# Dense experts with tokens on partitions, mixed at the end by ScalarE and POOL, and Sinkhorn iterations with free steps at the absorptions

## Chip, cores, metric

The kernel runs on the 8 cores of one Trainium2 chip, one sequence of 512 tokens per core. Nothing is exchanged between the cores. The time of an execution is that of the slowest core in microseconds; the figure for a kernel is the median over its runs.

## The reference, cut to what matters

Two transformer layers on x of 8 x 512 x 128. What the change touches is the feed-forward part of the first layer: eight dense experts, all computed for every token, and a routing by 20 Sinkhorn iterations over all 4096 tokens and 8 experts. Two experts per token are picked by the routing plan `pi`, and weighted with its first two columns.

```python
x = x + attention(layernorm(x))
xf = layernorm(x)                              # 4096 x 128
la = -(xf @ gate_W.T) / 0.05
for _ in range(20):
    la = la - logsumexp(la, axis=-1, keepdims=True)
    la = la - logsumexp(la, axis=-2, keepdims=True)
pi = exp(la)
_, top_idx = top_k(pi, 2)
g = einsum('nd,efd->enf', xf, W_gate)          # E = 8, F = 512
u = einsum('nd,efd->enf', xf, W_up)
y = einsum('enf,edf->end', silu(g) * u, W_down)
for k in range(2):
    out = out + y[top_idx[:, k], n] * pi[:, k:k + 1]
x = x + out                                    # then a second layer, with latent attention
```

## The kernel before

A front stage computes the first attention. Every core does it for all eight sequences, since the iterations need the routing logits of all tokens; each core then runs the whole Sinkhorn plan by itself, but the experts only for its own 512 tokens. `gated_experts` (from line 751) is the stage of the change. After it come the norm of the next layer, the latent attention and the second feed-forward part.

The stage has 32 steps (`STEPS`), step n being quarter c = n % 4 of the 512 hidden columns of expert e = n // 4. In a step TensorE runs `widen` (line 788): six fp32r matmuls of 128x128 by 512 tokens into two of six PSUM banks, for gate and up. ScalarE takes the silu of the gate half (line 856), VectorE multiplies it with the up half into `product`, a ring of four (line 917), and three steps later (`LAG`) TensorE runs `narrow` (line 801): one fp32 matmul that adds the quarter to the expert's output in bank 6, output features on partitions and 512 tokens in the columns. An fp32 matmul shows in the trace as two. After the fourth quarter ScalarE copies the bank to `yT` in SBUF (`take`, line 848). `widen` of step n waits until the product of step n - 3 is done.

The outputs must be weighted per token, so they are turned: `turn` (line 809) makes four transposes into bank 7, and `mix` on VectorE (line 900) adds the turned output, times the token's weight, into the residual `XB` with four operations of 128x128. Expert i is mixed at step 23 + i or when it is ready, whichever is later; the last one or two come after the loop.

The Sinkhorn plan (`class Plan`, from line 607) shares the loop. One iteration runs guarded, ahead of it; the other 19 run one per step from step 0, each on VectorE ahead of the step's product (`dve_sums`, line 695, six small operations), with the column total over partitions as a small matmul on TensorE (`pe_total`, line 690), which stands in TensorE's queue behind `widen` of the next step and ahead of its `narrow`. Iterations come in spans of 5, 5, 5 and 4 (`SPANS`). At the end of a span the scales are absorbed into the logarithms: `act_absorb` (line 675) loads another activation table, takes two logarithms, and after VectorE's two subtractions (`dve_absorb`, line 716) an exponential; a second table load brings silu back. Before, that happens in steps 4, 9, 14 and 18, behind the silu or product of that step, and the next step's iteration waits for it. Each engine's queue is in program order, written out by hand, with semaphores between the engines.

From step 20 on VectorE takes the plan, picks the two experts per token (`pick`) and forms the weights `p.mix` (`weigh`). After the last mix come statistics, the reciprocal root and the norm's transposes (lines 931 to 942).

Of the kernel before, what the change touches and what calls it, by code (L numbers as in the profile page):

```python
# [24 lines left out]
P = 128  # L25
# [25 lines left out]
MIX_STEP = 23  # L51
UP_EARLY = 2
FIRST_STEP, PACE = 0, (1, 1)
# [553 lines left out]
class Plan:  # L607
# [8 lines left out]
    def __init__(self, p, spent):  # L616
# [16 lines left out]
        self.span_start = {int(n) - s: i for i, (n, s) in enumerate(zip(ends, self.SPANS))}  # L633

# [89 lines left out]
def top_two(p, c, la, e, tmp, framed, framed_value):  # L724
# [18 lines left out]
    def weigh():  # L743
        for k, out in enumerate((mix, place)):
            c.link(v.tensor_tensor(out[:], first[k][:], e[:, :, k:k + 1].to_broadcast(shape), ALU.mult))
        c.link(v.tensor_tensor(mix[:], mix[:], place[:], ALU.add))
# [4 lines left out]
def gated_experts(p, name, plan):  # L751
# [7 lines left out]
    yT, xn = p.Z[:].rearrange("p n d -> p (n d)").rearrange("p (e t) -> p e t", e=E0), p.x4  # L759
# [7 lines left out]
    S = {k: p.sem(f"{name}_{k}") for k in ("upped", "silued", "multiplied", "narrowed", "y_taken", "y_turned", "dve", "act",  # L767
                                        "var", "guess", "normed", "x_turned", "x_high", "framed", "mixed")}
    hooks = {}
    if plan:  # L770
        for i in range(plan.iterations):
            hooks.setdefault(min(FIRST_STEP + i * PACE[0] // PACE[1], STEPS - 1), []).append(i)
    TURN = 7

    mix_at = {}
    for i in range(E0):
        mix_at.setdefault(max(MIX_STEP + i, (i + 1) * FC + LAG), []).append(i)

    with nc.Block() as block:  # L779
# [7 lines left out]
        def _(pe):  # L787
# [13 lines left out]
            def narrow(n):  # L801

                e, c = n // FC, n % FC
                pe.wait_ge(S["multiplied"], n + 1)
                if c == 0 and e:
                    pe.wait_ge(S["y_taken"], e)
                nc.tensor.matmul(bank[Y][:, :], down[:, e, c, :], product[n % RING][:, :], start=(c == 0), stop=(c == FC - 1)).then_inc(S["narrowed"], 1)  # L807

            def turn(e):

                pe.wait_ge(S["y_taken"], e + 1)
                if e:
                    pe.wait_ge(S["mixed"], e)
                elif plan:
                    pe.wait_ge(plan.S["logged"], len(plan.SPANS))
                for t in range(TT):
                    last = nc.tensor.transpose(bank[TURN][:, t * P:(t + 1) * P], yT[:, e, t * P:(t + 1) * P], p.ident[:, :])
                last.then_inc(S["y_turned"], 1)

            for n in range(STEPS):  # L820
# [7 lines left out]
                for e in mix_at.get(n, ()):  # L828
                    turn(e)
            for i in hooks.get(STEPS - 1, ()):  # L830
                plan.pe_total(pe, plan.GUARDED + i)
            for n in range(STEPS - LAG, STEPS):
                narrow(n)
            for e in sum((es for n, es in mix_at.items() if n >= STEPS), []):
                turn(e)
            pe.wait_ge(S["normed"], 1)
            for t in range(TT):
                last = nc.tensor.transpose(bank[Y][:, t * P:(t + 1) * P], xn[:, t, :], p.ident[:, :])
# [3 lines left out]
        def _(act):  # L842
# [5 lines left out]
            def take(e):  # L848
                act.wait_ge(S["narrowed"], (e + 1) * FC)
                a(yT[:, e, :], bank[Y][:, :], ACT.Copy).then_inc(S["y_taken"], 1)  # L850

            for n in range(STEPS):
# [3 lines left out]
                a(silu[n % 2][:, :], bank[n % PAIRS_UP * 2][:, :], ACT.Silu).then_inc(S["silued"], 1)  # L856
                if n >= LAG and (n - LAG) % FC == FC - 1:
                    take(n // FC - 1)
                for i in hooks.get(n, ()):
                    if i in plan.span_end:  # L860
                        plan.act_absorb(act, plan.span_end[i])
                        if n < STEPS - 1:
                            act.preload_act_table_set("silu_and_others")
            take(E0 - 1)
# [3 lines left out]
            a(p.XT_parts["high"][:, :], bank[Y][:, :], ACT.Copy).then_inc(S["x_high"], 1)  # L868

        @block.gpsimd  # L870
        def _(pool):
# [3 lines left out]
            if plan:  # L875
                plan.pool_maxima(pool)
                for n in range(SPLIT_EARLY, 2 * E0):
                    p.split["low"](pool, n)

        @block.vector  # L880
        def _(dve):
# [18 lines left out]
            def mix(i):  # L900

                dve.wait_ge(S["y_turned"], i + 1)
                for t in range(TT):
                    last = v.scalar_tensor_tensor(out=p.XB[:, t, :], in0=bank[TURN][:, t * P:(t + 1) * P], scalar=p.mix[:, t, i:i + 1],  # L904
                                                  in1=p.XB[:, t, :], op0=ALU.mult, op1=ALU.add)
                last.then_inc(S["mixed"], 1)
                dve.wait_ge(S["mixed"], i + 1)

            for n in range(STEPS):
                for i in hooks.get(n, ()):  # L910
                    plan.dve_sums(chain, i)
                for i in mix_at.get(n - 1, ()):
                    mix(i)
# [4 lines left out]
                for i in hooks.get(n, ()):  # L918
                    if i in plan.span_end:
                        plan.dve_absorb(chain, plan.span_end[i])  # L920
                if n == MIX_STEP - 3:
                    take_plan()
                if MIX_STEP - 3 <= n < MIX_STEP - 3 + TOP:
                    pick(n - MIX_STEP + 3)
                if n == MIX_STEP - 1:
                    weigh()
            for i in mix_at.get(STEPS - 1, ()):
                mix(i)
            for i in sum((es for n, es in mix_at.items() if n >= STEPS), []):
                mix(i)  # L930
# [11 lines left out]
            v.tensor_tensor(p.XT_parts["low"][:, :], bank[Y][:, :], p.XT_parts["high"][:, :].bitcast(F32), ALU.subtract)  # L942
# [950 lines left out]
```

## Time and profile before

| | us |
|---|---|
| median of 3 runs | 348.41 (347.64 to 349.03) |
| the profiled execution | 349.68 |
| its span, on its slowest core (core 7) | 348.0 |
| spans of the eight cores | 337.8 to 348.0 |
| busy in the span: TensorE / VectorE / ScalarE / POOL | 255.7 / 223.1 / 127.6 / 65.2 |
| first product of the stage to the statistics of its norm (core 7) | 114.76 to 213.26 |

Busy times of the whole span say little here: the stages have different limits, and the stage of the change takes some 98 us of the 348.0. The times in the rows below are microseconds from the span's start, on core 7.

### The profile page before, as it was taken

What the parts mean: (1) busy time and instruction counts of PE and PEld (TensorE: products, weight loads), DVE (VectorE), ACT (ScalarE), POOL (GpSimd) and SP (SyncE); (2) the same over time, 40 slices, a digit from 0 to 9 for tenths busy, and PEclk for the clock granted to TensorE, in tenths of its full rate; (3) what the DMA queues carried; (4) which work ended last, traced back from release to release, by engine and by line L of the source; (5) the groups of instructions that cost most, each with busy time, mean ns of one, the idle gap of its engine ahead of it and who ended that gap; (6) DMA issues with size and microseconds to landing.
All of it is one profiled execution on the core that took longest, in us unless ns stands there. A gap on an engine that the chain in (4) does not pass through costs nothing. (4 is left out here: it accounts for less than half of the span.)

```text
span 348.0 us, 3983 instructions; the slowest of 8 cores (337.8 to 348.0 us)
## 1 busy us (share of the span) xinstructions
PE 255.7 (73%) x1267; PEld 179.6 (52%) x1267; DVE 223.1 (64%) x616; ACT 127.6 (37%) x242; POOL 65.2 (19%) x73
## 2 busy tenths in 40 slices
PE   0055798999964788888799993857879998737860
PEld 0033798998753554545457661534545654324450
DVE  1587263699983998988968555475985570144731
ACT  1199036234511334344462322220124547613301
POOL 2000006246700660000000000075542001101000
PEclk9999998599996579999999998596995999985665
DMA  5898994000000000000000000066655000000001
GB/s 143 206 279 217 243 331 171 2 0 3 0 2 1 0 0 1 0 2 0 0 0 2 2 0 0 1 163 154 152 127 136 0 2 5 0 2 0 0 1 35
DMA packets 15545, 20.72 MB, mean 60 GB/s; under 512 B 3584, under 2 KB 9744, under 8 KB 15520
## 3 DMA queue, kind: packets, MB, share of 16 engines
q1 hardware_dynamic: 14160, 18.98, 20.5%
q10 hardware_dynamic: 1360, 1.45, 1.8%
q8 instruction: 11, 0.18, 0.2%
q14 instruction: 14, 0.11, 0.1%
HBM read 13.80 MB, written 0.26 MB: 40 GB/s over the span
## 5 line engine op out<-in xcount | busy, mean ns | idle before, releaser
L797 PE MATMUL bank<-XT_high,own_w_high 128*128 128x512 f32 x64 | 37.3, 582 | 3.2 <-PEq L152 3.2
L1317 DVE TENSOR_REDUCE own_la_latent_peak<-bank 128x1 f32<-128x512 f32 (+3 forms) x44 | 27.0, 638 | 13.7 <-PE bank L1164 13.4
L856 ACT ACTIVATE own_ffn_silu<-bank 128x512 f32<-128x512 f32 x32 | 18.7, 597 | 46.1 <-PE bank L797 46.0
L807 PE MATMUL bank<-own_ffn_product,own_w_raw 128*128 128x512 f32 x64 | 34.7, 630 | 0.2 <-ACT Z L850 0.2
L1276 ACT ACTIVATE own_la_prob<-bank 128x512 f32<-128x512 f32 (+1 forms) x44 | 23.2, 559 | 18.6 <-PE bank L1186 12.1
L917 DVE TENSOR_TENSOR own_ffn_product<-own_ffn_silu,bank 128x512 f32<-128x512 f32 x32 | 21.7, 681 | 11.4 <-DVE XB L904 5.7
L797 PE MATMUL bank<-XT_high,own_w_low 128*128 128x512 f32 x64 | 26.9, 421 | 0.0
L797 PE MATMUL bank<-XT_low,own_w_high 128*128 128x512 f32 x64 | 26.7, 417 | 0.0
L1161 PE MATMUL bank<-own_la_stack 96*128 96x512 f32 (+3 forms) x64 | 21.6, 411 | 6.7 <-DMA own_la_stack<-own_la_parts 4.9
L966 POOL TENSOR_TENSOR own_w_low<-own_w_raw,own_w_high 128x512 fp32r<-128x512 f32 x16 | 21.0, 1329 | 6.7 <-issue 6.7
L1186 PE MATMUL bank<-own_la_stack 98*128 98x512 f32 (+3 forms) x64 | 20.4, 406 | 1.8 <-issue 1.8
L1082 POOL TENSOR_TENSOR own_la_parts<-own_la_kr,own_la_parts 128x512 fp32r<-128x512 f32 x2 | 2.5, 1274 | 101.7 <-ACT own_la_parts L1289 101.7
L693 PE MATMUL bank<-plan_col,share 128*128 128x8 f32 x40 | 8.5, 285 | 16.1 <-DVE plan_col L714 12.6
L177 POOL TENSOR_TENSOR front_xn<-front_xn,front_total 128x512 f32<-128x512 f32 x8 | 8.6, 1075 | 58.6 <-DVE front_total L480 58.6
L693 PEld LDWEIGHTS bank<-plan_col,share 128*128 128x128 f32 x40 | 6.8, 212 | 24.6 <-DVE plan_col L714 20.6
L797 PEld LDWEIGHTS bank<-XT_high,own_w_high 128*128 128x128 f32 x64 | 13.3, 208 | 10.6 <-issue 6.1
L391 DVE BATCH_NORM_STATS2 ln_st<-X 128x6 f32<-128x128 f32 x64 | 13.5, 280 | 7.5 <-DMA X<-in_x 7.3
L1126 PE MATMUL bank<-XT_high,to_latent 128*128 128x512 f32 x32 | 16.3, 538 | 2.5 <-PEq L779 1.7
L1161 PEld LDWEIGHTS bank<-own_la_stack 96*128 96x128 f32 x64 | 12.6, 218 | 10.5 <-DMA own_la_stack<-own_la_parts 5.4
L797 PEld LDWEIGHTS bank<-XT_low,own_w_high 128*128 128x128 f32 x64 | 13.3, 208 | 7.3 <-issue 5.5
L207 PE MATMUL bank<-ident,front_xn 128*128 128x128 f32 x32 | 8.9, 435 | 10.9 <-ACT front_xn L330 10.9
L1186 PEld LDWEIGHTS bank<-own_la_stack 98*128 98x128 f32 x64 | 11.6, 214 | 7.9 <-issue 5.0
(319 smaller groups left out, 587.8 us busy)
## 6 DMA issues: line engine op xcount, KB each, us to landing
own_w_raw<-in_ffn_w SPq DMA_DIRECT2D x8, 768.0 KB, 16.0
own_la_stack<-own_la_parts SPq DMA_DIRECT2D x20, 128.0 KB, 2.6
own_la_stack<-Z SPq DMA_DIRECT2D x20, 128.0 KB, 2.4
X<-in_x SPq DMA_DIRECT2D x8, 256.0 KB, 6.9
w_wqT<-in_wqT SPq DMA_DIRECT2D x1, 512.0 KB, 7.6
w_wk<-in_wk SPq DMA_DIRECT2D x1, 512.0 KB, 7.6
w_wv<-in_wv SPq DMA_DIRECT2D x1, 512.0 KB, 8.4
w_wo<-in_wo SPq DMA_DIRECT2D x1, 512.0 KB, 8.8
```

The costliest lines, as they stand in the source:

```text
L391: last = v.bn_stats(ln["st"][:, n, :], x[:, first + n, :])
L693: self.nc.tensor.matmul(self.total, self.p.share[:, :], self.col[:, :], start=True, stop=True).then_inc(self.S["col_totaled"], 1)
L797: last = nc.tensor.matmul(o[:, :], matrix[of_weight][:, e, c * P:(c + 1) * P], p.XT_parts[of_token][:, :], start=(i == 0), stop=(i == len( ...
L807: nc.tensor.matmul(bank[Y][:, :], down[:, e, c, :], product[n % RING][:, :], start=(c == 0), stop=(c == FC - 1)).then_inc(S["narrowed"], 1)
L856: a(silu[n % 2][:, :], bank[n % PAIRS_UP * 2][:, :], ACT.Silu).then_inc(S["silued"], 1)
L917: v.tensor_tensor(product[n % RING][:, :], silu[n % 2][:, :], bank[n % PAIRS_UP * 2 + 1][:, :], ALU.mult).then_inc(S["multiplied"], 1)
L966: nc.gpsimd.tensor_tensor(rest, raw, rounded.bitcast(F32), ALU.subtract).then_inc(p.w1_split, 1)
L1126: last = nc.tensor.matmul(bank[PROJ[n % 2]][:, :], p.to_latent[weight][:, n, columns], p.XT_parts[token][:, :], start=(i == 0), stop=(i == ...
L1161: nc.tensor.matmul(o[:, n * nk:(n + 1) * nk], qs[i][0:3 * L1, h, t * P:nk], ks[i][0:3 * L1, h, 0:nk], start=(n == 0), stop=False)
L1186: last = nc.tensor.matmul(o[:, n * nq:(n + 1) * nq], ks[g][:, h, k * P:(k + 1) * P], qs[g][:, h, k * P:T], start=(n == 0), stop=(k < CUT a ...
L1276: a(prob[k][:, heads[0]:heads[0] + n, :], bank[SHIFT[j % 3]][:, 0:n * nq].rearrange("p (h q) -> p h q", h=n), ACT.Exp)\
L1317: v.tensor_reduce(peak[:, heads[0]:heads[0] + n, t], bank[banks[j % len(banks)]][:, 0:n * nk].rearrange("p (h k) -> p h k", h=n), AX, ALU. ...
```

## The change

`narrow` takes 128 tokens of the product as the stationary operand and the down weights as the moving one, four times per step, so that outputs land with tokens on partitions. `turn` and the mixes inside the loop go. ScalarE still copies the outputs of experts 0 to 6 to SBUF. Behind the last silu it multiplies them in place with the tokens' weights (28 operations of 128x128), POOL adds them to `XB` one after another, and VectorE then mixes in the last expert from PSUM. The iterations are spread: behind the step that ends a span come two steps without one; the absorption happens in the first of these. Iterations stand in steps 0 to 4, 7 to 11, 14 to 18 and 21 to 24, absorptions in steps 5, 12, 19 and 25, the plan is taken in step 26, and the weights are ready in step 28. The norm's transposes go to bank 0.

```diff
-MIX_STEP = 23
-FIRST_STEP, PACE = 0, (1, 1)
+ABSORB_STEPS = 2
...
+        self.step_of = [i + ABSORB_STEPS * sum(n < i for n in self.span_end) for i in range(self.iterations)]
+        self.absorb_at = {self.step_of[i] + 1: span for i, span in self.span_end.items()}
...
-        c.link(v.tensor_tensor(mix[:], mix[:], place[:], ALU.add))
+        return v.tensor_tensor(mix[:], mix[:], place[:], ALU.add)
...
-    yT, xn = p.Z[:].rearrange("p n d -> p (n d)").rearrange("p (e t) -> p e t", e=E0), p.x4
+    y, xn = p.Z[:].rearrange("p (e t) d -> p e t d", e=E0), p.x4
...
-    hooks = {}
+    hooks, absorb_at = {}, {}
     if plan:
-        for i in range(plan.iterations):
-            hooks.setdefault(min(FIRST_STEP + i * PACE[0] // PACE[1], STEPS - 1), []).append(i)
-    TURN = 7
-
-    mix_at = {}
-    for i in range(E0):
-        mix_at.setdefault(max(MIX_STEP + i, (i + 1) * FC + LAG), []).append(i)
+        absorb_at = plan.absorb_at
+        for i, n in enumerate(plan.step_of):
+            hooks.setdefault(n, []).append(i)
+    MIX_STEP = max(absorb_at, default=0) + 1
...
@@ -804,18 +802,11 @@
                 pe.wait_ge(S["multiplied"], n + 1)
                 if c == 0 and e:
                     pe.wait_ge(S["y_taken"], e)
-                nc.tensor.matmul(bank[Y][:, :], down[:, e, c, :], product[n % RING][:, :], start=(c == 0), stop=(c == FC - 1)).then_inc(S["narrowed"], 1)
-
-            def turn(e):
-
-                pe.wait_ge(S["y_taken"], e + 1)
-                if e:
-                    pe.wait_ge(S["mixed"], e)
-                elif plan:
-                    pe.wait_ge(plan.S["logged"], len(plan.SPANS))
                 for t in range(TT):
-                    last = nc.tensor.transpose(bank[TURN][:, t * P:(t + 1) * P], yT[:, e, t * P:(t + 1) * P], p.ident[:, :])
-                last.then_inc(S["y_turned"], 1)
+                    of_tile = slice(t * P, (t + 1) * P)
+                    last = nc.tensor.matmul(bank[Y][:, of_tile], product[n % RING][:, of_tile], down[:, e, c, :], start=(c == 0 and t == 0),
+                                            stop=(c == FC - 1 and t == TT - 1))
+                last.then_inc(S["narrowed"], 1)
...
-                for e in mix_at.get(n, ()):
-                    turn(e)
-            for i in hooks.get(STEPS - 1, ()):
-                plan.pe_total(pe, plan.GUARDED + i)
             for n in range(STEPS - LAG, STEPS):
                 narrow(n)
-            for e in sum((es for n, es in mix_at.items() if n >= STEPS), []):
-                turn(e)
-                last = nc.tensor.transpose(bank[Y][:, t * P:(t + 1) * P], xn[:, t, :], p.ident[:, :])
+                last = nc.tensor.transpose(bank[0][:, t * P:(t + 1) * P], xn[:, t, :], p.ident[:, :])
...
             def take(e):
                 act.wait_ge(S["narrowed"], (e + 1) * FC)
-                a(yT[:, e, :], bank[Y][:, :], ACT.Copy).then_inc(S["y_taken"], 1)
+                a(y[:, e], bank[Y][:, :].rearrange("p (t d) -> p t d", t=TT), ACT.Copy).then_inc(S["y_taken"], 1)
+
+            def scale(e):
+
+                if e == 0:
+                    act.wait_ge(S["weighed"], 1)
+                act.wait_ge(S["y_taken"], e + 1)
+                for t in range(TT):
+                    last = a(y[:, e, t, :], y[:, e, t, :], ACT.Copy, scale=p.mix[:, t, e:e + 1])
+                last.then_inc(S["scaled"], 1)
 
             for n in range(STEPS):
                 act.wait_ge(S["upped"], n + 1)
                 if n >= 2:
                     act.wait_ge(S["multiplied"], n - 1)
                 a(silu[n % 2][:, :], bank[n % PAIRS_UP * 2][:, :], ACT.Silu).then_inc(S["silued"], 1)
+                if n in absorb_at:
+                    plan.act_absorb(act, absorb_at[n])
+                    act.preload_act_table_set("silu_and_others")
                 if n >= LAG and (n - LAG) % FC == FC - 1:
                     take(n // FC - 1)
-                for i in hooks.get(n, ()):
-                    if i in plan.span_end:
-                        plan.act_absorb(act, plan.span_end[i])
-                        if n < STEPS - 1:
-                            act.preload_act_table_set("silu_and_others")
-            take(E0 - 1)
+            for e in range(E0 - 1):
+                scale(e)
-            a(p.XT_parts["high"][:, :], bank[Y][:, :], ACT.Copy).then_inc(S["x_high"], 1)
+            a(p.XT_parts["high"][:, :], bank[0][:, :], ACT.Copy).then_inc(S["x_high"], 1)
...
+            for e in range(E0 - 1):
+                pool.wait_ge(S["scaled"], e + 1)
+                if e:
+                    pool.wait_ge(S["added"], e)
+                nc.gpsimd.tensor_tensor(p.XB[:], p.XB[:], y[:, e], ALU.add).then_inc(S["added"], 1)
...
-            def mix(i):
-
-                dve.wait_ge(S["y_turned"], i + 1)
-                for t in range(TT):
-                    last = v.scalar_tensor_tensor(out=p.XB[:, t, :], in0=bank[TURN][:, t * P:(t + 1) * P], scalar=p.mix[:, t, i:i + 1],
-                                                  in1=p.XB[:, t, :], op0=ALU.mult, op1=ALU.add)
-                last.then_inc(S["mixed"], 1)
-                dve.wait_ge(S["mixed"], i + 1)
...
             for n in range(STEPS):
                 for i in hooks.get(n, ()):
                     plan.dve_sums(chain, i)
-                for i in mix_at.get(n - 1, ()):
-                    mix(i)
                 dve.wait_ge(S["silued"], n + 1)
                 if n >= RING:
                     dve.wait_ge(S["narrowed"], n - RING + 1)
                 v.tensor_tensor(product[n % RING][:, :], silu[n % 2][:, :], bank[n % PAIRS_UP * 2 + 1][:, :], ALU.mult).then_inc(S["multiplied"], 1)
-                for i in hooks.get(n, ()):
-                    if i in plan.span_end:
-                        plan.dve_absorb(chain, plan.span_end[i])
-                if n == MIX_STEP - 3:
+                if n in absorb_at:
+                    plan.dve_absorb(chain, absorb_at[n])
+                if n == MIX_STEP:
                     take_plan()
-                if MIX_STEP - 3 <= n < MIX_STEP - 3 + TOP:
-                    pick(n - MIX_STEP + 3)
-                if n == MIX_STEP - 1:
-                    weigh()
-            for i in mix_at.get(STEPS - 1, ()):
-                mix(i)
-            for i in sum((es for n, es in mix_at.items() if n >= STEPS), []):
-                mix(i)
+                if MIX_STEP <= n < MIX_STEP + TOP:
+                    pick(n - MIX_STEP)
+                if n == MIX_STEP + TOP:
+                    weigh().then_inc(S["weighed"], 1)
+                    dve.wait_ge(S["weighed"], 1)
+            dve.wait_ge(S["added"], E0 - 1)
+            dve.wait_ge(S["narrowed"], STEPS)
+            for t in range(TT):
+                last = v.scalar_tensor_tensor(out=p.XB[:, t, :], in0=bank[Y][:, t * P:(t + 1) * P], scalar=p.mix[:, t, E0 - 1:E0],
+                                              in1=p.XB[:, t, :], op0=ALU.mult, op1=ALU.add)
+            last.then_inc(S["mixed"], 1)
+            dve.wait_ge(S["mixed"], 1)
...
-            v.tensor_tensor(p.XT_parts["low"][:, :], bank[Y][:, :], p.XT_parts["high"][:, :].bitcast(F32), ALU.subtract)
+            v.tensor_tensor(p.XT_parts["low"][:, :], bank[0][:, :], p.XT_parts["high"][:, :].bitcast(F32), ALU.subtract)
```

## Rows read from the trace of the kernel before

**Rows 1.** Busy time in stretches: stretch, length, then each engine, PEclk, DMA share, GB/s.

```profile
95.00:103.00 8.00, 5.07 (x37) 4.11 (x36) 7.52 (x31) 1.96 (x7) 0.43 (x2) 0.98 0.00 0
...
147.00:167.00 20.00, 16.17 (x59) 9.60 (x58) 17.88 (x42) 9.68 (x16) 0.00 (x0) 1.00 0.00 1
...
187.00:203.00 16.00, 16.00 (x74) 11.30 (x73) 10.32 (x30) 4.18 (x7) 0.00 (x0) 1.00 0.00 1
...
260.00:280.00 20.00, 19.30 (x106) 11.37 (x106) 10.56 (x18) 10.44 (x21) 3.15 (x4) 0.75 0.30 70
```

**Rows 2.** Timeline of VectorE, steps 17, 18: start, length, operation, out<-in, count [idle before].

```profile
173.45 0.67 DVE L917 TENSOR_TENSOR own_ffn_product<-own_ffn_silu,bank 128x512 f32<-128x512 f32 x1
...
174.04 0.19 DVE L703 RECIPROCAL plan_col_scale<-bank 128x8 f32<-128x8 f32 x1
...
176.59 0.67 DVE L917 TENSOR_TENSOR own_ffn_product<-own_ffn_silu,bank 128x512 f32<-128x512 f32 x1
```

**Rows 3.** Timeline of TensorE in step 18: the column total.

```profile
173.57 0.39 PE L693 MATMUL bank<-plan_col,share 128*128 128x8 f32 x2 [0.39 <-DVE plan_col L714]
```

**Rows 4.** Timeline of ScalarE: the third absorption, and the silu of step 18.

```profile
162.13 1.28 ACT L678 ACT_TABLE_LOAD   x1
...
164.82 0.42 ACT L673 ACTIVATE plan_e<-la 128x256 f32<-128x256 f32 x1 [0.95 <-DVE la L721]
...
166.55 1.09 ACT L856 ACTIVATE own_ffn_silu<-bank 128x512 f32<-128x512 f32 x2
...
173.22 0.60 ACT L856 ACTIVATE own_ffn_silu<-bank 128x512 f32<-128x512 f32 x1 [2.63 <-PE bank L797]
```

**Rows 5.** Timeline of VectorE at the first absorption: products 4 and 5, row sums between.

```profile
129.90 0.68 DVE L917 TENSOR_TENSOR own_ffn_product<-own_ffn_silu,bank 128x512 f32<-128x512 f32 x1
...
132.04 0.42 DVE L706 TENSOR_REDUCE plan_row<-plan_e 128x32 f32<-128x256 f32 x1 [0.48 <-ACT plan_e L673]
...
133.95 0.69 DVE L917 TENSOR_TENSOR own_ffn_product<-own_ffn_silu,bank 128x512 f32<-128x512 f32 x1
```

**Rows 6.** Timeline of TensorE behind the last absorption: narrow, and the first turn.

```profile
179.29 1.02 PE L807 MATMUL bank<-own_ffn_product,own_w_raw 128*128 128x512 f32 x2
...
186.01 1.02 PE L807 MATMUL bank<-own_ffn_product,own_w_raw 128*128 128x512 f32 x2
...
186.87 0.60 PE L817 MATMUL bank<-ident,Z 128*128 128x128 f32 x4
```

**Rows 7.** Timelines of ScalarE and VectorE at the stage's end.

```profile
206.81 0.60 ACT L856 ACTIVATE own_ffn_silu<-bank 128x512 f32<-128x512 f32 x1 [0.78 <-PE bank L797]
...
212.10 1.13 DVE L904 SCALAR_TENSOR_TENSOR XB<-bank,mix,XB 128x128 f32<-128x128 f32 x4 [2.86 <-PE bank L817]
...
213.26 0.87 DVE L932 BATCH_NORM_STATS2 own_ffn_ln_st<-XB 128x6 f32<-128x128 f32 x4
```

**Rows 8.** Timeline of POOL: operations at four places.

```profile
88.36 1.08 POOL L177 TENSOR_TENSOR front_xn<-front_xn,front_total 128x512 f32<-128x512 f32 x1 [2.14 <-DVE front_total L480]
...
103.26 0.12 POOL L872 MEMSET own_ffn_starts<- 128x32 f32 x1 [7.83 <-POOLq L152]
...
103.44 0.10 POOL L874 MEMSET own_ffn_starts<- 128x4 f32 x1
...
268.56 1.27 POOL L1057 TENSOR_TENSOR XB<-XB,l_cprojb 128x512 f32<-128x512 f32 x1
```

**Rows 9.** Timeline of ScalarE: 128x128 with two per-partition operands, and with none.

```profile
17.16 3.19 ACT L330 ACTIVATE front_xn<-X,ln_t,ln_rstd 128x128 f32<-128x128 f32 x8 [0.43 <-DVE ln_t L441]
...
100.08 0.29 ACT L587 ACTIVATE wqkT_scaled<-l_wqkT 128x128 f32<-128x128 f32 x1
```

**Rows 10.** Timeline of TensorE in the front stage: fp32 pairs of 128 columns.

```profile
98.79 1.06 PE L573 MATMUL bank<-Z 128*128 128x128 f32 x8
...
99.69 0.39 PE L574 MATMUL bank<-Z 128*128 128x128 f32 x2
```

**Rows 11.** Cores: span and mean granted clock of TensorE.

```profile
core 2: 345.3 us, clock 0.887
```

More of the change, by code:

```diff
@@ L766, in gated_experts @@
     down = p.w1_raw[:, :, 2, :].rearrange("p e (c d) -> p e c d", c=FC)
-    S = {k: p.sem(f"{name}_{k}") for k in ("upped", "silued", "multiplied", "narrowed", "y_taken", "y_turned", "dve", "act",
+    S = {k: p.sem(f"{name}_{k}") for k in ("upped", "silued", "multiplied", "narrowed", "y_taken", "weighed", "scaled", "added", "dve", "act",
                                         "var", "guess", "normed", "x_turned", "x_high", "framed", "mixed")}
-    hooks = {}
+    hooks, absorb_at = {}, {}
     if plan:
-        for i in range(plan.iterations):
-            hooks.setdefault(min(FIRST_STEP + i * PACE[0] // PACE[1], STEPS - 1), []).append(i)
-    TURN = 7
-    mix_at = {}
-    for i in range(E0):
-        mix_at.setdefault(max(MIX_STEP + i, (i + 1) * FC + LAG), []).append(i)
+        absorb_at = plan.absorb_at
+        for i, n in enumerate(plan.step_of):
+            hooks.setdefault(n, []).append(i)
+    MIX_STEP = max(absorb_at, default=0) + 1
     with nc.Block() as block:
```

## Prediction

> **What bounds the kernel now.** I read first, for the slowest core, the busy time of the engines in stretches. While the Sinkhorn iterations run beside the experts, VectorE is busy 17.88 of 20.00 us and TensorE 16.17. In the stretch in which the outputs are mixed in, TensorE is busy without a break and VectorE 10.32 of 16.00 us [rows 1]. So the stage has two regimes, and the change touches both.
>
> In the first, the timeline of VectorE shows one step per iteration: the product of step 17 starts at 173.45 and that of step 18 at 176.59, 3.14 us, filled with the six small operations of an iteration and one product [rows 2]. TensorE has slack there: it sits idle for 0.39 us until VectorE's column sums are done, before it can form the column total [rows 3]. At an absorption the step takes 4.05 us (129.90 to 133.95), of which the first 2.14 pass before the row sums of the next iteration can start and the other 1.91 are that iteration and nothing else [rows 5]. On ScalarE the chain from the first table load to the next silu is 4.42 us (162.13 to 166.55): two table loads of 1.28, two logarithms, VectorE's two subtractions, one exponential [rows 4].
>
> In the second, after the last iteration, three steps without a mix take TensorE 6.72 us (179.29 to 186.01), 2.24 each, and `narrow` is 0.86 of it (186.01 to 186.87, where the turn of an output begins) [rows 6].
>
> The stage ends with a chain that nothing covers: the last silu starts at 206.81, then product, `narrow`, `take`, `turn`, the four mixing operations at 212.10, and the statistics of the norm at 213.26, 6.45 us in all [rows 7].
>
> **Part 1, two free steps at each absorption.** The iterations keep their order, but steps 5, 6, 12, 13, 19, 20 carry none. Measured from the start of the product that follows the closing row and column sums (t = 0): the silu of the next step starts 0.23 before (173.22 against 173.45 [rows 2, 4]) and ends at 0.38. ScalarE then runs its chain, 4.42 with the column total long there, so the silu of the second free step starts at 4.80 and its product at 5.43 (silu 0.60, handing over 0.03). VectorE is idle behind that silu, because that product stands ahead of the next iteration in its queue. A product takes 0.60 to the next operation (173.45 to 174.04 [rows 2]), the iteration 1.91 [rows 5], so the next regular product starts at 7.94, where 4.05 was needed before: 3.89 more, three times, 11.7 us. Two small costs come on top. After the first absorption `narrow` of step 4 stands in TensorE's queue behind the `take` that ScalarE does only after the reload, which delays the next column total by about 0.2; and at the half clock of the first steps the new `narrow` is about 0.1 longer. The closing sums of the last iteration thus end 12.0 us later, with six more steps of the experts done.
>
> **Part 2, the rest of the steps.** Before, from that point (176.59) to the last silu (206.81) it is 30.2 us: 12 steps of TensorE at 2.24, and six turns with their waits [rows 2, 6, 7]. After, the turns and VectorE's mixes are gone and six steps are left. The new `narrow` is eight load-and-multiply pairs of 128 columns where it was two of 512. The nearest row is a group of eight such pairs in the front stage: 98.79 to 99.69, 0.90 us at a granted clock of 0.98 [rows 1, 10]; so 0.90 against 0.86, and a step of 2.28. In the regular steps the added 0.04 lies in the idle 0.39 [rows 3]; it would cost in full if that were gone.
> TensorE doesn't run through, though. The fourth absorption stands on ScalarE behind the silu of step 25: that silu ends at 0.37, the next one starts at 4.8, the `take` of expert 5 follows 0.49 behind it (two silus in a row take 1.09 [rows 4]) and ends at 5.9. `narrow` of step 24 waits for it; TensorE, two steps on, would have come there at 4.9 (column total and start 0.4, two steps 4.56), so it waits 1.0. Queued behind it are four times `narrow` and `widen`, 9.1 us; the last silu starts at 15.1. Gain 15.1, less 12.0 from part 1: the last silu comes 3.1 us earlier, at 203.7. The picking of experts on VectorE (the same operations as before) ends at about 11 on this scale and hides behind TensorE; so does the weighing.
>
> **Part 3, the mixing at the end.** ScalarE's 28 scalings and POOL's seven additions all stand behind the last silu in ScalarE's queue. An addition of two 128x512 fp32 tiles takes POOL 1.27, and an operation that waits for POOL's own last one starts 0.06 behind its end (103.26 and 0.12, then 103.44) [rows 8]: 1.33 each, a chain. Below that bounds a POOL multiplication with one broadcast operand, 1.08. A scaling of 128x128 on ScalarE is not in the trace with one per-partition operand: with none it takes 0.29 alone, with two (scale and bias) eight take 3.19, 0.40 each [rows 9]. I take 0.30 when they follow each other, since one operand lies between none and two and consecutive operations overlap; the ends 0.29 and 0.40 stay for the range. The Trainium skill has a price for this ("ScalarE: Activation LUTs", section "What ACT_TABLE_LOAD costs"): about 93 ns per pointer operand and as much overlap between neighbours; it would give 0.29 each, and the sum below would not move by 0.1.
> The new chain from the last silu: 0.49 to the first scaling, 1.28 for the four of expert 0, 0.08 to POOL, seven additions 9.25, 0.04 to VectorE, and 1.16 for the four mixing operations that stay (212.10 to 213.26 [rows 7]): 12.3 us, where it was 6.45. Loss 5.85. ScalarE's scalings end at 0.49 + 8.4 = 8.9 and hide behind POOL; the last four `narrow` and the table load for the norm hide there too. TensorE is idle longer before the norm's transposes; the next stage is left as it is.
>
> **The sum.** +12.0 - 15.1 + 5.85 = +2.75 us. On the profiled execution 348.0 of span become 350.75; on the median, 348.41 + 2.75 = 351.2. (The profiled execution itself took 349.68, a little over the runs.)
>
> **The rivals.**
> *Not slower: the last core loses its dip of clock.* The time is that of the slowest core. Core 7, the profiled one, spans 348.0 and the next, core 2, 345.3 [rows 11]; core 7 has a stretch at 260 to 280 us with a granted clock of 0.75 while TensorE is busy 19.30 of 20.00 [rows 1]. If in the new kernel no core that is late in the front has such a stretch, the last core is one like core 2: 345.3 + 2.75 is 348.05 of span, and with the runs' distance to the span (348.41 - 348.0) 348.5; with that of the profiled execution (1.7) 349.7. It decides when the dip is worth over 1 us on the last core. Against it: the three runs lie close together, at 347.64 to 349.03, so the dip, or one like it, seems to belong to them all. I take 349.2 for it.
> *The tail is quicker.* With POOL at 1.08 + 0.06 ScalarE's pace (1.20 per expert) decides: 0.49 + 8.4 + 0.08 + 1.08 + 0.04 + 1.16 = 11.3, so 350.2.
> *ScalarE is the bound of the tail.* At 0.40 per scaling the last is done at 0.49 + 11.2 = 11.7, and 0.08 + 1.27 + 0.04 + 1.16 follow: 14.2, so 353.1. For it: the two-operand row is the nearest in kind.
> *The loads of `narrow` are not hidden.* Then a pair takes twice 0.1125, `narrow` 1.80, 0.94 more. A regular step grows by 0.94 - 0.39 = 0.55, 11 times after the first absorption, and the four last periods by 0.94: +6.0 + 3.8 - 1.0 (the wait for `take` is covered), about 360. The rows speak against it: eight pairs with eight different weights in 0.90 [rows 10]. The Trainium skill ("TensorE: Matmul & The Clock Gate", section "The mechanism" in the part on packing) lists, among what overlaps, weight loads only where the row group differs (a background buffer is named just above as another way), and here all pairs use all rows; read strictly, that would make this rival the forecast, and the trace disagrees.
> *It works better than I read it.* If VectorE did not wait for the reload at the free steps (behind its subtractions stand the exponential and the second load, 164.82 to 166.55 [rows 4], and the silu with 0.63: 2.4 us of each 7.94), three of these would give 7.1 back, about 344. The order of both queues speaks against it.
>
> **How the numbers follow.** Forecast (350.2 to 352.4) 0.55; dip lost 0.17; quick tail 0.08; ScalarE as bound 0.10; loads not hidden 0.03; better than read 0.07. A measurement of this kernel can tell about 0.5%, 1.74 us, from no change: slower means over 350.15, faster under 346.7. Faster: 0.07. Same: the dip case and some of the quick tail, 0.22. Slower: the rest, 0.71. The range takes in the dip case and ScalarE as bound: 348.9 to 353.2.
>
> **What would show it.** Right: VectorE's products at the free steps about 5.4 and 2.5 us apart after each absorption, 7.9 for the three; regular steps still 3.1; `narrow` at 0.9; a wait of `narrow` for `take` after the fourth absorption; the last silu 3 us earlier; seven additions of POOL at 1.3 in a row, with VectorE waiting for them about 10 us; the statistics 2.75 us later. Wrong: TensorE's idle time before the column totals gone, scalings at 0.40, additions that overlap the loop, or a stage after the norm that differs in length.

## The result and the profile after

The changed kernel takes 352.48 us, median of 20 runs, against 349.18 of the kernel before (20 runs): 3.3 us more. The ratio is 1.0074, with a 95% interval of 1.0041 to 1.0108; it leaves out slow runs, in which one die was disturbed or the time lay over 1.5% above the fastest. The interval lies above one, so the changed kernel is slower, by about 0.7%. The forecast was 351.2, with a range of 348.9 to 353.2, and slower.

A time is that of the last of eight cores, and what else happens to that core moves it by several microseconds. So the kernels are compared below by the stage itself, on every core of one profiled execution: from the start of the first product to the start of the last silu, and from there to the start of the norm's statistics (the tail), each read from the timelines of VectorE and ScalarE. Means of eight cores in us, with the lowest and highest stage:

| kernel | to the last silu | tail | stage |
|---|---|---|---|
| before | 92.18 | 6.45 | 98.63 (98.30 to 99.07) |
| changed | 88.95 | 13.09 | 102.04 (101.53 to 102.43) |
| difference | -3.23 | +6.64 | +3.41 |
| forecast of the difference | -3.1 | +5.85 | +2.75 |

The free steps, on the slowest core (core 0) of the changed kernel, timeline of VectorE at the third absorption:

```profile
170.02 1.27 DVE L904 TENSOR_TENSOR own_ffn_product<-own_ffn_silu,bank 128x512 f32<-128x512 f32 x2
...
175.33 0.69 DVE L904 TENSOR_TENSOR own_ffn_product<-own_ffn_silu,bank 128x512 f32<-128x512 f32 x1 [2.39 <-ACT own_ffn_silu L850]
...
177.77 0.67 DVE L904 TENSOR_TENSOR own_ffn_product<-own_ffn_silu,bank 128x512 f32<-128x512 f32 x1
...
180.89 0.68 DVE L904 TENSOR_TENSOR own_ffn_product<-own_ffn_silu,bank 128x512 f32<-128x512 f32 x1
```

Two products run right behind one another at 170.02, where the closing sums end. The next one, in the second free step, waits 2.39 us for a silu, and a regular product starts at 177.77, 7.75 behind the first. Then the steps go on at 3.12, as before [rows 2]. The timeline of ScalarE beside it shows what the silu waits for:

```profile
170.43 1.28 ACT L679 ACT_TABLE_LOAD   x1
171.73 0.23 ACT L681 ACTIVATE plan_row_log<-plan_row 128x32 f32<-128x32 f32 x1
171.86 0.16 ACT L683 ACTIVATE plan_col_log<-bank 128x8 f32<-128x8 f32 x1
172.97 0.42 ACT L674 ACTIVATE plan_e<-la 128x256 f32<-128x256 f32 x1 [0.95 <-DVE la L722]
...
174.70 1.13 ACT L850 ACTIVATE own_ffn_silu<-bank 128x512 f32<-128x512 f32 x2
```

Load, logarithms, exponential, load, silu: 4.27 us from 170.43 to 174.70, where it was 4.42 [rows 4].

Behind the fourth absorption, timeline of TensorE:

```profile
187.32 0.39 PE L694 MATMUL bank<-plan_col,share 128*128 128x8 f32 x2 [0.37 <-DVE plan_col L715]
...
189.92 1.05 PE L807 MATMUL bank<-own_w_raw,own_ffn_product 128*128 128x128 f32 x8
...
193.10 1.13 PE L807 MATMUL bank<-own_w_raw,own_ffn_product 128*128 128x128 f32 x8 [0.73 <-ACT Z L835]
...
195.46 1.05 PE L807 MATMUL bank<-own_w_raw,own_ffn_product 128*128 128x128 f32 x8
...
197.74 1.05 PE L807 MATMUL bank<-own_w_raw,own_ffn_product 128*128 128x128 f32 x8
...
202.30 3.73 PE L807 MATMUL bank<-own_w_raw,own_ffn_product 128*128 128x128 f32 x32
```

The column total still waits for VectorE (0.37). TensorE stands idle for 0.73 ahead of `narrow` of step 24 because of the `take` behind ScalarE's table load. Two steps across this wait take 5.54 us (189.92 to 195.46). From there a step takes 2.28 us (195.46 to 197.74, again to 200.02 and 202.30), so the wait costs 0.98 in all; the last four `narrow` follow in one piece.

The end of the stage, timelines of ScalarE, POOL and VectorE on the same core:

```profile
202.49 0.60 ACT L850 ACTIVATE own_ffn_silu<-bank 128x512 f32<-128x512 f32 x1 [0.79 <-PE bank L795]
...
202.99 8.27 ACT L843 ACTIVATE Z<-Z,mix 128x128 f32<-128x128 f32 x28
...
204.33 2.69 POOL L876 TENSOR_TENSOR XB<-XB,Z 128x512 f32<-128x512 f32 x2 [78.31 <-ACT Z L843]
...
207.51 6.88 POOL L876 TENSOR_TENSOR XB<-XB,Z 128x512 f32<-128x512 f32 x5 [0.49 <-POOL XB L876]
...
214.43 1.13 DVE L917 SCALAR_TENSOR_TENSOR XB<-bank,mix,XB 128x128 f32<-128x128 f32 x4 [10.61 <-POOL XB L876]
...
215.59 0.87 DVE L922 BATCH_NORM_STATS2 own_ffn_ln_st<-XB 128x6 f32<-128x128 f32 x4
```

The last silu starts at 202.49, 28 scalings follow it, POOL adds from 204.33 on, and VectorE waits 10.61 us for POOL before it mixes in the last expert. This is the chain that took the place of `narrow`, `take`, `turn` and mix [rows 7].

### The profile page after: what moved, and what is told of

Same layout as the page of the kernel before. It is cut to its first block and busy times, and to the rows that moved or that the text cites. A ratio compares the mean times of both kernels' runs of the same rounds, so it can differ in the third digit from the quotient of the medians.

```text
span 351.9 us, 4304 instructions; the slowest of 8 cores (339.1 to 351.9 us)
## 1 busy us (share of the span) xinstructions
PE 253.4 (72%) x1423; PEld 194.1 (55%) x1427; DVE 214.9 (61%) x588; ACT 134.6 (38%) x269; POOL 74.1 (21%) x80
## 5 line engine op out<-in xcount | busy, mean ns | idle before, releaser
L807 PE MATMUL bank<-own_w_raw,own_ffn_product 128*128 128x128 f32 x256 | 35.7, 286 | 1.5 <-ACT Z L835 1.5
L807 PEld LDWEIGHTS bank<-own_w_raw,own_ffn_product 128*128 128x128 f32 x256 | 32.5, 196 | 3.1 <-issue 2.3
L795 PE MATMUL bank<-XT_high,own_w_high 128*128 128x512 f32 x64 | 29.9, 468 | 3.2 <-PEq L151 3.2
L876 POOL TENSOR_TENSOR XB<-XB,Z 128x512 f32<-128x512 f32 x7 | 8.8, 1264 | 79.5 <-ACT Z L843 78.3
```

Source lines behind the costliest of these rows:

```text
L795: last = nc.tensor.matmul(o[:, :], matrix[of_weight][:, e, c * P:(c + 1) * P], p.XT_parts[of_token][:, :], start=(i == 0), stop=(i == len( ...
L807: last = nc.tensor.matmul(bank[Y][:, of_tile], product[n % RING][:, of_tile], down[:, e, c, :], start=(c == 0 and t == 0), stop=(c == FC - ...
```

## The experiments

Each kernel ran in one profiled execution, the last two of the table in 10 and 12 executions. Beside them on the same chips the kernel before took 349.75 us in one execution and 349.17 as the median of 23. Single times differ by some microseconds with what befalls the last core, so the verdicts rest on the stage. Its eight values per kernel spread by 0.5 to 1.6 us, in the first row by 2.4.

| kernel | to the last silu | tail | stage |
|---|---|---|---|
| changed, without free steps | 90.61 | 13.09 | 103.69 |
| before, with two free steps | 89.25 | 14.71 | 103.95 |
| changed, with one free step | 87.15 | 13.09 | 100.25 |
| changed, first scalings inside the loop | 88.66 | 9.92 | 98.58 |
| changed, POOL in two chains | 88.64 | 12.86 | 101.50 |
| changed, mixing on VectorE | 88.52 | 7.14 | 95.66 |
| mixing on VectorE, no free step | 90.11 | 4.80 | 94.91 |
| mixing on VectorE, one free step | 87.00 | 4.80 | 91.80 |

My theory was that the tail costs the time and the free steps give a little back. The rivals were that the free steps themselves cost it, and, for the tail, that something other than POOL's chain sets its length.

**One half of the change undone: no free steps.**

```diff
-        self.step_of = [i + ABSORB_STEPS * sum(n < i for n in self.span_end) for i in range(self.iterations)]
-        self.absorb_at = {self.step_of[i] + 1: span for i, span in self.span_end.items()}
+        self.step_of = list(range(self.iterations))
+        self.absorb_at = {self.step_of[i]: span for i, span in self.span_end.items()}
```

and on ScalarE `take` stands ahead of the absorption, where both are in one step, as in the kernel before.

> The changed kernel with the iterations as before (one per step from step 0, absorptions in steps 4, 9, 14, 18); outputs and mixing stay as changed. Measured by the stage: first product to the norm's statistics, mean of eight cores, 98.63 us before and 102.04 after the change. Theory (the tail of additions costs, the free steps pay a little): the last silu comes at 92.1 - 6 x 0.45 for the turns + 12 x 0.04 for the longer narrow = 89.9 behind the first product, the tail stays 13.1, the stage is 103.0. Rival (the free steps are what costs, the mixing is about even): the stage falls to 98 or under.

Measured: last silu 90.61, tail 13.09, stage 103.69, 353.93 us. The stage is longer than with the free steps (102.58 on its shortest core, against 102.43 on the longest of the changed kernel), so these don't cost the time. Timeline of VectorE on core 4, products of steps 4 and 5 and the row sums between them:

```profile
124.41 0.68 DVE L904 TENSOR_TENSOR own_ffn_product<-own_ffn_silu,bank 128x512 f32<-128x512 f32 x1
...
126.55 0.42 DVE L707 TENSOR_REDUCE plan_row<-plan_e 128x32 f32<-128x256 f32 x1 [0.48 <-ACT plan_e L674]
...
128.46 0.69 DVE L904 TENSOR_TENSOR own_ffn_product<-own_ffn_silu,bank 128x512 f32<-128x512 f32 x1
```

The absorption takes 4.05 again, as before [rows 5]. The tail is the same 13.09 though the weights were ready in step 21: it doesn't matter when they are ready if ScalarE comes to them only behind the last silu.

**The other half alone: free steps, old outputs and mixing.** The kernel before, with the same `step_of` and `absorb_at` as in the change, and

```diff
-MIX_STEP = 23
+MIX_STEP = 29
```

> The kernel before with the free steps of the change and its own outputs and mixing; the weights are ready in step 28, so mixes stand at steps 29, 30, 31 and five behind the loop. Theory (free steps only move steps, and late weights put the mixing behind the loop whoever does it): last silu at 89.8, then five turns and mixes one after the other at 1.9 each behind narrow, a tail of 12.8, stage 102.6. Rival (only the scaling and adding on ScalarE and POOL costs, the free steps are a gain of 3.1): stage 95.5.

Measured: last silu 89.25, tail 14.71, stage 103.95, 352.84 us. So free steps without another way of mixing are worse still: they bring the weights in step 28, and five outputs are turned and mixed behind the loop. The tail is 1.9 longer than the 12.8 that I expected. Timelines of VectorE and TensorE on core 4:

```profile
205.47 1.13 DVE L905 SCALAR_TENSOR_TENSOR XB<-bank,mix,XB 128x128 f32<-128x128 f32 x4 [1.96 <-PE bank L820]
...
214.87 1.13 DVE L905 SCALAR_TENSOR_TENSOR XB<-bank,mix,XB 128x128 f32<-128x128 f32 x4 [1.34 <-PE bank L820]
...
216.03 0.87 DVE L932 BATCH_NORM_STATS2 own_ffn_ln_st<-XB 128x6 f32<-128x128 f32 x4
...
206.74 0.63 PE L820 MATMUL bank<-ident,Z 128*128 128x128 f32 x4 [1.38 <-DVE XB L905]
...
208.74 1.09 PE L820 MATMUL bank<-ident,Z 128*128 128x128 f32 x4 [1.38 <-DVE XB L905]
```

A mix takes 1.13 as before, but the four transposes ahead of it take 1.09 instead of 0.60 [rows 6] from 208.74 on. Busy time in stretches on the same core:

```profile
201.00:205.30 4.30, 4.30 (x17) 2.11 (x15) 1.74 (x5) 0.94 (x2) 0.00 (x0) 1.00 0.00 0
...
208.70:216.00 7.30, 3.26 (x12) 2.15 (x12) 3.38 (x12) 0.00 (x0) 0.00 (x0) 0.50 0.00 0
```

TensorE's granted clock is 1.00 up to 205.30 and 0.50 (the lower of its two levels) from 208.70, after 3.4 us in which it mostly waited for VectorE. On this core, whose tail is 14.95 and so 2.15 over what I expected, three groups of transposes, each 0.46 longer with VectorE waiting for it, make up 1.4. A turn with its mix also takes 2.0 at the full clock (206.74 to 208.74), where I had 1.9: 0.5 for five of them. On the three cores with a tail of 14.48 two groups ran at 1.09.

**One free step instead of two.**

```diff
-ABSORB_STEPS = 2
+ABSORB_STEPS = 1
```

and on ScalarE `take` ahead of the absorption, where both are in one step.

> The changed kernel with one free step at each absorption instead of two: the next span's first iteration stands in the step right behind the absorption, ahead of its product on VectorE; ScalarE copies an output out ahead of an absorption where both fall into one step. Mixing as changed, behind the last silu. Theory (free steps only move steps: VectorE's 2.4 us of waiting for the table load is filled by the iteration, but the step that is left out comes later at TensorE's 2.28): each of three absorptions takes 5.3 instead of 7.8 us and leaves one step more for the end, net -3 x 0.2 to 0.3: last silu 0.8 earlier, tail 13.1, stage 101.2. Rival (the waiting behind the reload is a true loss of the change): the stage falls by 3 x 1.9 = 5.7 to 96.3.

Measured: last silu 87.15, 1.8 earlier than with two, stage 100.25 with an unchanged tail. (Its 352.64 us in one execution belong to core 4, which has an ordinary stage of 100.15 and lost its time behind it, with a granted clock of 0.74 from 260 to 280 us.) Timelines of VectorE (first absorption) and TensorE (behind the last one) on core 1:

```profile
128.12 1.27 DVE L904 TENSOR_TENSOR own_ffn_product<-own_ffn_silu,bank 128x512 f32<-128x512 f32 x2
...
131.55 0.42 DVE L707 TENSOR_REDUCE plan_row<-plan_e 128x32 f32<-128x256 f32 x1 [0.48 <-ACT plan_e L674]
...
133.47 0.69 DVE L904 TENSOR_TENSOR own_ffn_product<-own_ffn_silu,bank 128x512 f32<-128x512 f32 x1
...
183.78 1.05 PE L807 MATMUL bank<-own_w_raw,own_ffn_product 128*128 128x128 f32 x8
...
186.04 1.05 PE L807 MATMUL bank<-own_w_raw,own_ffn_product 128*128 128x128 f32 x8
```

The row sums start at 131.55 and the product behind them at 133.47: from the product at 128.12 it is 5.35 us for two steps, as expected. TensorE goes from `narrow` to `narrow` at 2.26 with no wait for `take`, which here stands ahead of the absorption; that is 0.98 of the gain, and it was missing in what I expected. It comes of where the last absorption falls between two `take`, not of the free step itself. The rival's 5.7 is far off. By the three kernels, absorptions cost 4.05, 5.35 and 7.75 us with none, one and two free steps. A step that is left for the end costs 2.28. So the first free step gains 2.28 - 1.30 = 1.0 per absorption, and the second loses 2.40 - 2.28 = 0.1, because VectorE has nothing to do in it while ScalarE loads its table. At the first absorption, where a late column total comes on top, the second loses 0.5: from the closing product to the second regular product behind it it takes 11.21 with two free steps and 8.44 with one (VectorE, means of eight cores). With 0.98 for `take`, 0.1 at each of the other two absorptions and 0.1 in the first four steps that makes up the 1.8.

**First scalings inside the loop.**

```diff
                 a(silu[n % 2][:, :], bank[n % PAIRS_UP * 2][:, :], ACT.Silu).then_inc(S["silued"], 1)
+                if n in (STEPS - 3, STEPS - 2):
+                    scale(n - STEPS + 3)
...
-            for e in range(E0 - 1):
+            for e in range(2, E0 - 1):
```

> The changed kernel with the scalings of experts 0 and 1 moved behind the silus of steps 29 and 30, where ScalarE is idle; nothing else. Theory (the stage ends with POOL's chain of seven additions, which starts too late): additions start 4.5 us earlier, the third waits for its scaling behind the last silu, so five additions instead of seven follow that: stage 102.04 - 3.1 = 98.9. Rival (TensorE's last narrows or ScalarE's 28 scalings set the end): within 0.5 of 102.0.

Measured: tail 9.92, 3.17 less, stage 98.58, 350.34 us. Timelines of POOL and VectorE on the slowest core (core 1):

```profile
200.48 1.27 POOL L878 TENSOR_TENSOR XB<-XB,Z 128x512 f32<-128x512 f32 x1 [73.59 <-ACT Z L843]
...
202.76 1.28 POOL L878 TENSOR_TENSOR XB<-XB,Z 128x512 f32<-128x512 f32 x1 [1.01 <-ACT Z L843]
...
205.36 6.89 POOL L878 TENSOR_TENSOR XB<-XB,Z 128x512 f32<-128x512 f32 x5 [1.32 <-ACT Z L843]
...
212.29 1.12 DVE L919 SCALAR_TENSOR_TENSOR XB<-bank,mix,XB 128x128 f32<-128x128 f32 x4 [7.45 <-POOL XB L878]
```

The third addition starts at 205.36, behind the first scaling after the last silu; five additions follow each other and VectorE's mix starts at 212.29, right behind them. The chain on POOL sets the end, and its start counts.

**The mixing on VectorE.** `scale` and POOL's additions are taken out, and VectorE mixes each copied output as soon as weights and copy are there:

```diff
+            def mix(i):
+                dve.wait_ge(S["y_taken"], i + 1)
+                for t in range(TT):
+                    last = v.scalar_tensor_tensor(out=p.XB[:, t, :], in0=y[:, i, t, :], scalar=p.mix[:, t, i:i + 1],
+                                                  in1=p.XB[:, t, :], op0=ALU.mult, op1=ALU.add)
+                last.then_inc(S["mixed"], 1)
+                dve.wait_ge(S["mixed"], i + 1)
```

> The changed kernel with the scalings of ScalarE and the additions of POOL taken out and done by VectorE, four scalar_tensor_tensor per expert from the copied outputs, from step 28 on as soon as the weights are there. Theory (the tail is late work on slow engines, VectorE has room): three mixes fit before the last product, then four of 1.16 and the last expert from PSUM: tail 7.0, stage 95.9. Rival (the late weights alone cost, VectorE is as late): above 99.

Measured: tail 7.14, stage 95.66, 345.54 us. Timeline of VectorE on core 1:

```profile
197.48 1.14 DVE L889 SCALAR_TENSOR_TENSOR XB<-Z,mix,XB 128x128 f32<-128x128 f32 x4
...
203.25 4.66 DVE L889 SCALAR_TENSOR_TENSOR XB<-Z,mix,XB 128x128 f32<-128x128 f32 x16
...
207.95 1.13 DVE L916 SCALAR_TENSOR_TENSOR XB<-bank,mix,XB 128x128 f32<-128x128 f32 x4
...
209.11 0.87 DVE L921 BATCH_NORM_STATS2 own_ffn_ln_st<-XB 128x6 f32<-128x128 f32 x4
```

A mix takes 1.14 us with its input in SBUF, like 1.13 from PSUM [rows 7]. Three run between products, four behind the last product (4.66), then the last expert at 207.95. So the tokens-on-partitions layout isn't what costs; with the weights as late as they are, doing the mixing on slower engines behind the last silu is.

**POOL's additions in two chains.**

```diff
+            sums = ((p.XB[:], 0), (y[:, 1], 2), (p.XB[:], 3), (y[:, 1], 4), (p.XB[:], 5), (y[:, 1], 6), (p.XB[:], 1))
```

where the last adds the second accumulator, `y[:, 1]`, to `XB`, and an addition waits for the one before the last of POOL, the final one for the last.

> The changed kernel with POOL's seven additions in two chains that take turns (the residual, and the copy of expert 1's output, added to the residual last), so that no addition but the last waits for the one just ahead of it. In the changed kernel an addition takes 1.26 us and the next starts 0.15 behind its end, once 0.49. Theory A (the 0.15 is the wait for POOL's own last operation): additions 2 to 6 follow each other every 1.27 or less, tail 12.7 to 13.0. Theory B (the 0.15 is POOL's cost of starting an instruction with two semaphores to wait for): still 1.41 apart, tail 13.3 to 13.6.

Measured: tail 12.86, stage 101.50. Timeline of POOL on core 2:

```profile
204.88 1.27 POOL L880 TENSOR_TENSOR Z<-Z 128x512 f32<-128x512 f32 x1 [1.06 <-ACT Z L843]
...
206.10 1.27 POOL L880 TENSOR_TENSOR XB<-XB,Z 128x512 f32<-128x512 f32 x1
...
209.75 1.28 POOL L880 TENSOR_TENSOR Z<-Z 128x512 f32<-128x512 f32 x1
...
211.11 1.26 POOL L880 TENSOR_TENSOR XB<-XB,Z 128x512 f32<-128x512 f32 x1
```

Additions that don't depend on the one just ahead start 1.22 apart, the last one, which does, 1.36. In the changed kernel the pace is 1.40 (the five from 207.51 take 6.88 with the last one's 1.26). So waiting for its own last operation costs POOL 0.14 to 0.18 an addition. Theory A holds. The tail is only 0.23 shorter because the second addition now waits for the scaling of expert 2 (1.06).

**VectorE's mixing without free steps, and with one.** Both as in the mixing on VectorE, with the iterations of the first and of the third experiment.

> VectorE mixes from the copied outputs inside the loop (as in the run with the mixing on VectorE), and the iterations stand as before, without free steps; the weights are ready in step 21, so six mixes stand in steps 21 to 27 and one in step 31. Theory: the last silu as in the run without free steps (89.5 to 91.9, mean 90.6), the last mix from PSUM right behind the last narrow: tail 4.8; stage 95.4, like the 95.7 with two free steps: the free steps neither gain nor lose. Rival (the free steps are a gain of their own once the tail is short): stage 97 or more.

> VectorE mixes inside the loop, and one free step at each absorption; the weights are ready in step 25, one mix per step from there to step 31. Theory: last silu at 88.2 (0.8 before that with two free steps), tail 4.8, stage 93.0 to 93.7, 5 us under the 98.63 before: 343.5 us or 0.985 of the time before. Rival (a shorter stage is given back behind it, where the last core may meet a stretch of low clock): ratio within 0.5% of one.

Measured: without free steps, stage 94.91 and 345.32 us (median of 10 runs), ratio to the kernel before 0.9919 (0.9848 to 0.9990). With one, stage 91.80 and 342.32 us (median of 12 runs), ratio 0.9941 (0.9902 to 0.9980). (These ratios rest on at most six of the 23 runs of the kernel before, among them one of 343.5; by the medians of all runs, 349.17 before, the second is 6.9 us faster, and the stage has lost 98.63 - 91.80 = 6.83.) The rival, that the time is given back behind the stage, wanted a ratio within 0.5% of one, which this interval doesn't rule out. The median of the eight cores speaks against it: as a median over all runs it spans 341.70 before and 335.35 with one free step, 6.35 less. Timelines of VectorE and TensorE with one free step, on the slowest core (core 5):

```profile
203.67 1.13 DVE L889 SCALAR_TENSOR_TENSOR XB<-Z,mix,XB 128x128 f32<-128x128 f32 x4
...
205.23 1.13 DVE L916 SCALAR_TENSOR_TENSOR XB<-bank,mix,XB 128x128 f32<-128x128 f32 x4 [0.43 <-PE bank L807]
...
206.40 0.87 DVE L921 BATCH_NORM_STATS2 own_ffn_ln_st<-XB 128x6 f32<-128x128 f32 x4
...
201.40 3.73 PE L807 MATMUL bank<-own_w_raw,own_ffn_product 128*128 128x128 f32 x32
```

The mix of the last copied output ends ahead of `narrow`, and VectorE waits only for the last expert's columns: a tail of 4.80. By the stage this version is shorter than both kernels, and against the kernel before its ratio lies under one. I expected a stage of 93.0 to 93.7; the last silu comes at 87.00 instead of 88.2, nearly as early as with one free step above (87.15). What I expected without free steps, that they neither gain nor lose, is wrong for the first of the two: with an equal tail, one free step is worth 3.1 us here (94.91 to 91.80), close to three absorptions at 1.0.

## Why the prediction was right

**The two regimes, and what moves between them.** Right. The regular steps kept 3.1 us, the steps of the second regime took the 2.28 that were forecast for a `narrow` of 0.90, and the eight loads stayed hidden behind the matmuls. The rival by which loads and matmuls take turns is out: it wanted 1.80 for a `narrow`, and a step longer by 0.94. This also decides the strict reading of the Trainium skill ("TensorE: Matmul & The Clock Gate", section "The mechanism") that I set against the rows: with all pairs in one row group the loads were hidden, and the measurement decides.

**Free steps.** Right in mechanism, slightly oversized. Forecast 7.94 for an absorption with its two free steps, measured 7.75: ScalarE's two logarithms, with both sums there, start 0.13 apart (4.27 for the chain). In the rows that I took 4.42 from, the second logarithm started at 163.69, just behind the column total, which I had thought long there (timeline of TensorE before, core 7):

```profile
163.26 0.39 PE L693 MATMUL bank<-plan_col,share 128*128 128x8 f32 x2 [0.40 <-DVE plan_col L714]
```

The rival by which VectorE doesn't wait for the reload is out: it waited 2.39.
The closing sums of the last iteration end 11.3 us later, measured from the first product on core 7, where 12.0 was forecast: 176.59 [rows 2] less 114.76 before, and 182.66 less 109.51 after, timeline of VectorE:

```profile
109.51 0.69 DVE L904 TENSOR_TENSOR own_ffn_product<-own_ffn_silu,bank 128x512 f32<-128x512 f32 x1
...
182.66 1.27 DVE L904 TENSOR_TENSOR own_ffn_product<-own_ffn_silu,bank 128x512 f32<-128x512 f32 x2
```

The wait of `narrow` for `take` was forecast at 1.0; it shows as 0.73 of idle time and costs 0.98. Together the last silu comes 3.23 earlier, against 3.1.

**The tail.** The term that was mis-sized: 13.09 instead of 12.3. Its parts on core 0, forecast and measured: to the first scaling 0.49 and 0.50; to POOL's first addition 1.85 and 1.84; the seven additions 9.25 and 10.06; the rest 1.20 and 1.20. I took 0.06 for an operation of POOL that waits for its own last one, from two small memsets [rows 8]. Between additions of 128x512 it is 0.14, so 1.40 instead of 1.33 for a pace; the experiment with two chains shows that this is the wait. And ahead of the third addition there is a gap of 0.49, 0.35 more than ahead of the others. That is the whole 0.8.
The scalings took 0.29 each ((8.27 - 0.39) / 27), just under my 0.30. The Trainium skill's price ("ScalarE: Activation LUTs", section "What ACT_TABLE_LOAD costs") gave 0.29, and the trace agrees. The rival with ScalarE as the bound at 0.40 is out, and so is the quick tail: an addition takes 1.26, not 1.08.

**The last core's dip.** Not lost. The slowest core of the changed kernel's profiled execution:

```profile
core 0: 351.9 us, clock 0.863
...
260.00:280.00 20.00, 17.68 (x96) 10.32 (x95) 11.51 (x21) 9.27 (x19) 3.78 (x4) 0.74 0.35 81
```

It has the same stretch of lower clock at 260 to 280 us as core 7 had before [rows 1], and so have cores 2 and 4 (0.74). In the 20 runs of the changed kernel the last core is 4.3 us behind the median core (median of these distances), in 23 runs of the kernel before 4.8. So the last core stands out about as far in either kernel, and the difference of the stages goes through to the time. The median core, as a median over runs, spans 341.70 before and 345.85 after; that is 4.2 more, in runs of different series, where the stages differ by 3.4.

**The sum.** On core 7 of both kernels, +11.3 - 14.9 + 6.6 = +3.0, in place of +12.0 - 15.1 + 5.85 = +2.75 (14.9 follows from the last silu, 92.05 behind the first product before and 88.44 after). The mean of eight cores is +3.4 and the median moved by 3.3. That the sum came so close is in part luck: on core 7 the loss of part 1 was forecast 0.7 too large, and that offsets most of the tail, which was forecast 0.8 too small.

## What to carry to other kernels

Work that is taken off a busy engine and queued behind the last instruction of a loop comes out of the loop's shadow: count the whole new chain from there on (here 13.1 us of small operations on two engines, against 6.4), and ask first which engine has room inside the loop. VectorE had it, and the same layout with the mixing on VectorE is 3.0 us shorter than before where the change is 3.4 longer.
A free step beside a latency pays as long as another engine can use it: the first one per absorption gained 1.0 us, the second nothing, because the work that it held waited for the same table load.
And where late data feed a tail, look at when they are needed, not only when they are ready.

## What the runs showed of the hardware that I had not expected

POOL starts an addition 0.05 ahead of the end of the one before when it needn't wait for it, and 0.08 to 0.15 behind when it does: 1.22 against 1.36 to 1.42 for 128x512 fp32. The gap of 0.49 ahead of the third addition of the changed kernel is on all eight cores (0.49 to 0.50); it isn't there in the kernels where that addition waits for a scaling or belongs to the other chain, and its cause stays open. TensorE fell to its lower clock within a tail of small waits (0.50 from 208.70 us on in the kernel before with free steps), which made each group of four transposes 0.46 longer. What sets off the dip at 260 to 280 us on some cores stays open too. On core 7 before it is worth about 4 us: that core took 134.7 us from the norm's statistics to its end, the other seven 129.7 to 131.3. In the profiled executions one core has it before (0.75) and three have it after (0.74); whether the change bears on that, one execution of each can't tell.
